# First blocks and tail blocks of the expert bins filled instead of all of them, early output products moved a slot forward, body 0's front a slot later

## What was changed

The 32 transfers that filled all bins in bodies 1 to 3 are gone. One transfer in body 1, slot 0 fills the first 128 rows of each expert's bin. After the last scattered tile's counts are known (body 15, slot 6), the bins' ends are copied to `tail_at`, and eight transfers write 128 rows behind the end of each bin, before the flush reads its first rows. The bins are enlarged by 1024 rows. The choice of blocks keeps the negated head in `head`, which turns the comparisons round, and `left` is now only formed for blocks that exist. In bodies 1 to 4 the output product (`residual_product`) stands in front of slot 1's adjacency groups instead of behind slot 2's groups and front steps. In body 0 the first four front steps stand in slot 7 instead of 6, 6, 7, 7, and one adjacency group moves from slot 6 to slot 7.

```diff
@@ -19,12 +19,12 @@
 MAIN = {-2: EVEN, -1: (0, 1, 1, 0, 0, 1, 0, 0, 5, 1, 0, 1, 1, 1, 1, 0),
-        0: (0, 0, 0, 0, 0, 0, 1, 2, 2, 2, 3, 2, 2, 3, 3, 3),
+        0: (0, 0, 0, 0, 0, 0, 0, 3, 2, 2, 3, 2, 2, 3, 3, 3),
         1: (0, 0, 0, 2, 2, 2, 2, 2, 2, 2, 2, 2, 2, 2, 2, 2),
         2: (0, 0, 2, 2, 2, 2, 2, 2, 2, 2, 2, 2, 2, 2, 2, 2),
         3: (0, 3, 2, 2, 2, 2, 2, 2, 2, 2, 2, 2, 2, 2, 2, 3)}
 LEAD = {0: (4, 3, 3, 3, 3, 3), 1: (4, 3, 2), 2: (3, 3), 3: (4,)}
-FRONT = {0: (6, 6, 7, 7, 8, 8, 9, 10, 11, 12, 12, 13, 14, 15, 15, 15),
+FRONT = {0: (7, 7, 7, 7, 8, 8, 9, 10, 11, 12, 12, 13, 14, 15, 15, 15),
          1: (2, 2, 3, 3, 4, 5, 6, 7, 8, 9, 10, 11, 12, 13, 14, 15),
...
@@ -129,7 +128,7 @@
 
-        bins = nc.dram_tensor("bins", (SPACE, REC), F32)
+        bins = nc.dram_tensor("bins", (SPACE + EXPERTS * P, REC), F32)
         wd_rows = nc.dram_tensor("wd_rows", (EXPERTS, P, 4 * P + P // 2), F32)
...
@@ -173,7 +173,8 @@
         got_late = carve(0, 2 * PICKS * REC).rearrange("p (n j c) -> p n j c", n=2, j=PICKS)
-        wd_late = carve(2304, PICKS * (4 * P + P // 2)).rearrange("p (j n) -> p j n", j=PICKS)
+        spare = carve(4480, REC)
+        wd_late = carve(2080, PICKS * (4 * P + P // 2)).rearrange("p (j n) -> p j n", j=PICKS)
         H3 = carve(4864, 4 * T).rearrange("p (k n) -> p k n", k=4)
...
@@ -250,7 +251,7 @@
         table_in, part_step, part_in = sem("table_in"), sem("part_step"), sem("part_in")
-        zero_in = [sem(f"zero_in{n}") for n in range(AREAS)]
+        zero_in, tail_step, swept = sem("zero_in"), sem("tail_step"), sem("swept")
         start_v, start_a, start_p, start_c = sem("start_v"), sem("start_a"), sem("start_p"), sem("start_c")
...
@@ -357,14 +358,17 @@
 
-            def clear_bins(n):
-
-                area, part = n // PARTS, n % PARTS
-                size = SPACE // AREAS
-                width = size * REC // P // PARTS
-                cells_of = bins.ap()[area * size:(area + 1) * size].rearrange("(p n) c -> p (n c)", p=P)
-                sp.dma_start(cells_of[:, part * width:(part + 1) * width],
-                             nodes[:].rearrange("p j d -> p (j d)")[:, 0:width]).then_inc(zero_in[area], 16)
+            def fill_first_blocks():
+
+                sp.dma_start(bins.ap()[0:EXPERTS * P].rearrange("(p n) c -> p (n c)", p=P),
+                             nodes[:].rearrange("p j d -> p (j d)")[:, 0:EXPERTS * REC]).then_inc(zero_in, 16)
+
+            def fill_behind_tails():
+
+                sp.wait_ge(tail_step, 2)
+                for e in range(EXPERTS):
+                    first = sp.value_load(tail_at[0:1, e:e + 1], min_val=0, max_val=SPACE - 1)
+                    sp.dma_start(bins.ap()[bass.ds(first, P, EXPERTS)], spare).then_inc(swept, 16)
 
...
@@ -396,10 +400,8 @@
                             small_weights()
-                    if i in (1, 2, 3):
-                        k = SLOTS * (i - 1) + s
-                        for n in range(AREAS * PARTS * k // (3 * SLOTS), AREAS * PARTS * (k + 1) // (3 * SLOTS)):
-                            clear_bins(n)
+                    if i == 1 and s == 0:
+                        fill_first_blocks()
                     if i == 3 and s % 2 == 0:
...
@@ -408,8 +410,7 @@
                     if s == 9 and batch:
-                        for n in range(AREAS):
-                            sp.wait_ge(zero_in[n], 16 * PARTS)
+                        sp.wait_ge(zero_in, 16)
                         c.wait(ctrl_step, -4, 10)
...
@@ -419,7 +420,9 @@
                     if s == 13 and i == TILES - 1:
+                        fill_behind_tails()
                         c.wait(scat_in, -1, 16 * BLOCKS)
+                        sp.wait_ge(swept, 16 * EXPERTS)
                         late_rows(0)
...
@@ -464,7 +467,7 @@
             constant(lane[:], [[0, 1]], 0, 1)
-            constant(need[:], [[0, 1]], EXPERTS, EXPERTS)
+            constant(need[:], [[0, 1]], BASE + EXPERTS, EXPERTS)
             constant(offset[:], [[0, EXPERTS], [EXPERTS * P, PICKS]], 0, 0)
...
@@ -490,8 +493,8 @@
                     if scatter and s == 1:
-                        if i - 2 < AREAS:
-                            pool.wait_ge(zero_in[i - 2], 16 * PARTS)
+                        if i == 2:
+                            pool.wait_ge(zero_in, 16)
                         c.wait(dest_step, -2, 5)
...
@@ -856,14 +860,13 @@
 
-                nc.vector.tensor_tensor(cand[:], over_picks(head[:]), offset[:], ALU.add).then_inc(mark, 1)
+                least = float(BASE + EXPERTS * (1 if flush else P))
+                nc.vector.tensor_tensor(cand[:], over_picks(head[:]), offset[:], ALU.subtract).then_inc(mark, 1)
                 after(1)
-                nc.vector.scalar_tensor_tensor(out=has[:], in0=cand[:], scalar=float(EXPERTS * (1 if flush else P)),
-                                               in1=over_picks(tail[:]), op0=ALU.add, op1=ALU.is_le
-                                               ).then_inc(mark, 1)
+                nc.vector.tensor_tensor(has[:], cand[:], over_picks(tail[:]), ALU.add).then_inc(mark, 1)
                 after(2)
-                nc.vector.scalar_tensor_tensor(out=key[:], in0=has[:], scalar=float(BASE), in1=cand[:],
-                                               op0=ALU.mult, op1=ALU.subtract).then_inc(mark, 1)
+                nc.vector.scalar_tensor_tensor(out=key[:], in0=has[:], scalar=least, in1=cand[:],
+                                               op0=ALU.is_ge, op1=ALU.mult).then_inc(mark, 1)
                 after(3)
...
@@ -876,12 +879,13 @@
                 after(7)
-                nc.vector.scalar_tensor_tensor(out=head[:], in0=taken[:], scalar=float(EXPERTS * P), in1=head[:],
+                nc.vector.scalar_tensor_tensor(out=head[:], in0=taken[:], scalar=float(-EXPERTS * P), in1=head[:],
                                                op0=ALU.mult, op1=ALU.add).then_inc(mark, 1)
                 nc.vector.tensor_scalar(row_at[:, r], row_at[:, r], SPACE - 1, None, ALU.bitwise_and
                                         ).then_inc(mark, 1)
                 if flush:
-                    nc.vector.tensor_tensor(left[:], over_picks(tail[:]), cand[:], ALU.subtract).then_inc(mark, 1)
+                    nc.vector.scalar_tensor_tensor(out=left[:], in0=has[:], scalar=least, in1=has[:],
+                                                   op0=ALU.is_ge, op1=ALU.mult).then_inc(mark, 1)
                     nc.vector.tensor_tensor(chosen[:], over_turns(key[:]), best[:, 0:PICKS].unsqueeze(2).broadcast_to(
...
@@ -1064,7 +1068,12 @@
                         destinations(c, -1)
+                        c.wait(dest_step, -1, 5)
+                        nc.vector.tensor_copy(tail_at[:], tail[:]).then_inc(tail_step, 1)
                         c.wait(ctrl_step, -4, 10)
+                        dve.wait_ge(tail_step, 1)
+                        nc.vector.tensor_scalar(tail_at[:], tail_at[:], SPACE - 1, None, ALU.bitwise_and
+                                                ).then_inc(tail_step, 1)
                         choose(0)
...
@@ -1203,6 +1212,10 @@
                 for s in range(SLOTS):
+                    if ffn and s == 1 and i <= 4:
+                        c.wait(y_ready, -1, 1)
+                        c.wait(dest_step, -1, 0)
+                        residual_product()
                     for tile, g in groups_at(i, s):
...
@@ -1228,7 +1241,7 @@
                         product(ps_f[:, 1], [(mean, front_a[:])]).then_inc(var_done, 1)
-                    if ffn and s == 2:
+                    if ffn and s == 2 and i > 4:
                         c.wait(y_ready, -1, 1)
                         c.wait(dest_step, -1, 0)
                         residual_product()

```

More of the change, by code:

```diff
@@ L61, in gnn_mamba_moe @@
     SPACE = EXPERTS * 2048
-    AREAS, PARTS = 4, 8
     assert TILES % 2 == 0 and TILES >= 6 and GROUPS % RING == 0 and GROUP * GROUPS == J
@@ L144, in gnn_mamba_moe @@
         dest = sb("dest", [P, BLOCKS], U32)
+        tail_at = sb("tail_at", [P, EXPERTS], U32)
         offset = sb("offset", [P, EXPERTS, PICKS])
@@ L563, in _ @@
             act.wait_ge(start_a, 2)
-            act.wait_ge(start_v, 11)
+            act.wait_ge(start_v, 12)
             def logit_columns(c, front):
@@ L802, in _ @@
             nc.vector.tensor_copy(tail[:], head[:]).then_inc(start_v, 1)
+            nc.vector.tensor_scalar(head[:], head[:], -1.0, float(BASE), ALU.mult, ALU.add).then_inc(start_v, 1)
             part = J // 8
@@ L833, in _ @@
             nc.vector.tensor_tensor(expo[:, 0], ident[:, 0:EXPERTS], vec("bg", 0, EXPERTS), ALU.mult).then_inc(start_v, 1)
-            dve.wait_ge(start_v, 10)
+            dve.wait_ge(start_v, 11)
             nc.vector.reduce_sum(bg_col[:], expo[:, 0], AX).then_inc(start_v, 1)
@@ L844, in _ @@
                     nc.vector.tensor_tensor(rest, rest, bd_parts[:, n], ALU.subtract).then_inc(part_step, 1)
-            dve.wait_ge(start_v, 11)
+            dve.wait_ge(start_v, 12)
```

(2 more changed lines are left out.)

## The program it belongs to

```python
def reference(x, adj, ...):
    x = x + gnn(layernorm(x), adj, ...)
    x = x + ffn(layernorm(x), ...)
    return x

def gnn(x, adj, ...):
    h = relu(adj @ x @ gcn_w + gcn_b)            # adj is 8192 x 8192, f32
    h = layernorm(h) * ln_g + ln_b
    xz = h @ w_in                                # mamba, 256 channels, 16 states
    xc, z = xz[:, :256], xz[:, 256:]
    u = silu(causal_conv4(xc) + conv_b)
    dbc = u @ w_xp
    dt = softplus(dbc[:, :8] @ w_dt + b_dt)
    B, C = dbc[:, 8:24], dbc[:, 24:]
    state_t = exp(dt * A) * state_t-1 + dt * B * u     # along the 8192 nodes
    y = (state_t @ C + u * D_skip) * silu(z)
    return y @ w_out

def ffn(x, ...):
    H = gelu(x @ W1 + b1)                        # 128 -> 512
    probs = softmax(H @ Wg + bg)                 # 8 experts
    e = argmax(probs)
    return probs[e] * (H @ Wd[e] + bd[e])
```

## Where the time went without the edit

| | |
|---|---|
| time, median of 3 | 1708.79 us (1708.24 to 1717.01) |
| the profiled execution | 1713.96 us, span 1712.2 us |
| VectorE (DVE) busy | 1516.5 us, 89% |
| TensorE (PE) busy | 1426.8 us, 83% |
| ScalarE (ACT) busy | 904.2 us, 53% |
| GpSimd (POOL) busy | 791.5 us, 46% |
| transfers bins<-nodes (clearing) | x32, 516.0 KB each, median 8.5 us to landing, 215.4 to 490.6 us |
| stretch 140 to 230 us | DVE busy 75.84 us, DMA share 0.89 |
| stretch 230 to 323 us | DVE busy 84.18 us, DMA share 0.94 |
| stretch 323 to 414 us | DVE busy 85.68 us, DMA share 0.95 |
| stretch 414 to 510 us | DVE busy 90.04 us, DMA share 0.96 |
| stretch 600 to 700 us | DVE busy 97.23 us, DMA share 0.87 |

### One profiled run, no edit

One profiled execution on the slowest core, in us unless ns is written; L12 is line 12 of the kernel. 1 busy time (PEld: TensorE's weight loads), 2 busy tenths in 40 slices (PEclk: granted clock), 3 DMA queues, 4 the chain that ended last, 5 costly groups with the idle time before them and its releaser, 6 DMA issues. The chain is left out here.

```text
span 1712.2 us, 16034 instructions
## 1 busy us (share of the span) xinstructions
PE 1426.8 (83%) x4115; PEld 668.0 (39%) x4115; DVE 1516.5 (89%) x1931; ACT 904.2 (53%) x1580; POOL 791.5 (46%) x395
## 2 busy tenths in 40 slices
PE   5998888888879998998898989989989894535478
PEld 2433333333334444443343434444444442123244
DVE  8057979999999999999999999999999999998843
ACT  3043536373536647383837465564748384655531
POOL 0013334444544455554555555555555555457532
PEclk9999999999999999999999999999999997676689
DMA  8878989999999898898898898988988885423440
GB/s 311 282 260 311 329 325 338 337 343 382 352 351 314 307 319 300 293 313 281 296 316 296 290 313 287 318 286 303 317 300 305 287 299 190 154 99 137 154 131 15
DMA packets 157805, 476.91 MB, mean 279 GB/s; under 512 B 19693, under 2 KB 41760, under 8 KB 157586
## 3 DMA queue, kind: packets, MB, share of 16 engines
q1 hardware_dynamic: 114098, 324.56, 53.9%
q10 hardware_dynamic: 38560, 139.48, 23.7%
q0 software_dynamic: 5056, 11.87, 1.8%
HBM read 445.75 MB, written 32.97 MB: 280 GB/s over the span
## 5 line engine op out<-in xcount | busy, mean ns | idle before, releaser
L1215 PE MATMUL ps_adj<-ring,nodes 128*128 128x512 f32 x2048 | 962.7, 618 | 108.7 <-DMA ring<-adj 58.3
L503 POOL TENSOR_TENSOR h_c<-hidden,bc_ring 128x1024 f32<-128x1024 f32 x256 | 602.2, 2352 | 841.4 <-DVE inject L1087 641.8
L1004 DVE TENSOR_TENSOR_SCAN hidden<-decay,state,inject 128x512 f32<-128x512 f32 x512 | 627.4, 1267 | 36.4 <-ACT decay L590 13.4
L1215 PEld LDWEIGHTS ps_adj<-ring,nodes 128*128 128x128 f32 x2048 | 393.1, 197 | 625.6 <-issue 458.3
L590 ACT ACTIVATE decay<-dt_sb,negA 128x512 f32<-128x512 f32 x512 | 340.2, 713 | 31.9 <-issue 18.4
L1087 DVE TENSOR_TENSOR inject<-dtu_sb,bc_ring 128x1024 f32<-128x1024 f32 x256 | 314.0, 1227 | 7.1 <-DMA bc_ring<-bc_dram 6.2
L1047 DVE TENSOR_TENSOR y_sum<-y_sum,h_c 128x1024 f32<-128x1024 f32 x224 | 273.6, 1221 | 9.8 <-POOL h_c L503 6.7
L583 ACT COPY state<-hidden 128x2 f32<-128x2 f32 x255 | 49.0, 192 | 415.9 <-DVE hidden L1004 415.3
L480 POOL DMA_INDIRECT out<-o_sb,out_at x68 | 101.5, 1492 | 65.9 <-DVE o_sb L905 51.6
L475 POOL DMA_INDIRECT bins<-rec,dest x60 | 86.8, 1447 | 10.3 <-issue 9.7
L1141 PE MATMUL ps_e<-wd_ring,H 128*128 128x128 f32 x448 | 61.3, 293 | 9.5 <-ACT H L726 9.5
(11 more groups left out here) (202 smaller groups left out, 1273.0 us busy)
## 6 DMA issues: line engine op xcount, KB each, us to landing
ring<-adj SPq DMA_DIRECT2D x512, 512.0 KB, 5.9
bc_ring<-bc_dram ACTq DMA_DIRECT2D x256, 512.0 KB, 6.1
wd_ring<-wd_rows SPq DMA_DIRECT2D x64, 288.0 KB, 3.4
bins<-nodes SPq DMA_DIRECT2D x32, 516.0 KB, 8.5
got<-bins SPq DMA_DIRECT2D x60, 129.0 KB, 3.5
nodes<-x_rows ACTq DMA_DIRECT2D x8, 512.0 KB, 12.1
x_tile<-x_rows SPq DMA_DIRECT2D x16, 256.0 KB, 7.3
wd_rows<-Wd SPq DMA_DIRECT2D x8, 256.0 KB, 8.0
```

The source lines that it names most:

```text
L503: nc.gpsimd.tensor_tensor(h_c[:, s % 2], hidden[:, s % 2], over_halves(bc_ring[:, s % BC_RING, 1]), ALU.mult).then_inc(hc_ready, 1)
L1004: scan = nc.vector.tensor_tensor_scan(hidden[:, s % 2, h], decay[:, s % 2, h], inject[:, h], state[:, h, s:s + 1], ALU.mult, ALU.add)
L1215: last = nc.tensor.matmul(ps_adj[:, 0], nodes[:, m], ring[:, g % RING, m % GROUP], start=(m == 0), stop=(m == J - 1))
```

## Timing with the edit

Change in run time: -0.45%.

The changed kernel takes 1702.66 us (median of 13 executions, 1700.7 to 1705.86) against 1710.91 us for the kernel before, measured beside it (13 executions, 1707.54 to 1717.01): a ratio of 0.9955, 95% interval 0.9943 to 0.9966, so 0.45% or about 8 us faster. The profiled execution has a span of 1704.1 us, before 1712.2 us.

A forecast was written before the change was run, and what follows sets the result against it. VectorE was taken to set the pace from 124 us on, through its idle time in the recurrence. Terms -3 - 3 - 1 + 1 + 1 made about -5 us, giving 1703.5 us, range 1694 to 1710.

The forecast's parts named there:

- body 0: Body 0, front a slot later: 6.01 us decay wait goes, 3.09 us front wait grows by as much; 1 us lost.
- bodies 2 to 4: Waits of about 2.2 us each for the output product's bank go, the delayed front returns most; 3 us gained in all.
- body 1: Earlier output product removes its 10.0 us bank wait, but the front's own chain remains; 3 us gained.
- the end: Eight fills must land before the first late rows are read, and ScalarE is already late; 1 us lost.
- the clears: 16.5 MB of clears leave a stretch with DMA 94 to 96% busy, where VectorE hardly waits for DMA; 1 us gained.

## Looking back

### Why the prediction was right, and where it was not

The prediction said 1703.5 us, about 5 us less than before, most likely within half a per cent. The kernel took 1702.66 us against 1710.91 us. The direction and the range held. Of the terms of the sum, that of body 0 (1 us lost) was right, that of bodies 2 to 4 (3 us gained) about right as a sum but not in its parts, those of body 1 (3 us gained) and of the end (1 us lost) were too large, and that of the clears (1 us gained) was much too small.

That the time came within 1 us of the forecast is in part luck. The forecast started from 1708.79 us, a median of three, and the kernel before took 1710.91 us in 13 executions; the gain was 8.2 us where 5 us was forecast, and the two errors, 2.1 and 3 us, nearly cancel. The 3 us are those of the clears; of the other terms body 1 gave 1.7 us less than forecast, bodies 2 to 4 gave 1.1 us more and the end lost 1 us less, which nearly cancels too.

**The main cause.** The gain is in two parts of nearly the same size, which together make about their sum. Moving the output product alone gave 0.22% (ratio 0.9978, 0.9962 to 0.9994), filling the bins in the new way alone 0.24% (0.9976, 0.9961 to 0.9992), both together 0.55% (0.9945, 0.9925 to 0.9965; 1701.42 us, with 1712.69 us for the kernel before beside it). The third part, body 0's later front, costs about 1 us. The part of the bins is that of the bytes: with 30 transfers of 516 KB put back at their old places, into a tensor that nothing reads, the kernel went from 0.9945 back to 0.9978 (0.9959 to 0.9998). That interval just touches the one of the kernel without them; the firmer comparison is with a kernel timed beside it, which makes all 32 clears, but none in body 3, and came to 0.9925 (0.9905 to 0.9945).

**The term for the clears was mis-sized.** The prediction held that VectorE hardly waits for DMA in the stretch with the clears, and put 1 us on them. That reading is true and the conclusion from it is not. It looked at the waits of the bound engine that name a DMA; the clears act several links further back. They delay the adjacency transfers, so TensorE's groups come late (17.6 us of such waits in 400 to 600 us before, 9.7 us after), so the front's first product is late, ScalarE sits in program order in front of the step that waits for it, and the decay that stands behind that step reaches VectorE late. In the profile VectorE's wait then reads "ACT decay". With the product moved and the clears left, the front's first product of body 4 ran at 505.43 us, 9.4 us behind the gated sum at 496.1 us, and body 4 took 100.3 us; without the clears it ran at 491.50 us, 2.1 us ahead of the gated sum at 493.6 us, and body 4 took 92.7 us. Part of the lateness is TensorE's clock. It had stood idle for 3.18 us in front of the last three groups, the granted clock was then 0.50 (the lower level, 1.2 GHz) for 5.9 us, and their 12 matmuls took 8.45 us, against 5.42 us at a clock of 1.00 without the clears. The rows of the kernel before already showed the result: the decay waits in 100 to 520 us were 8.9 us in three places, the longest 6.0, so 2.9 us in two others, and these, both in body 4, had no term in the sum. By the ratios the term is about 4 us (0.24% of 1712.69 us) alone and between 5 and 6 us (from 0.9978 to 0.9945) on top of the moved product; by the medians it is 5.1 and 7.3 us.

Where the clears stood mattered more than how many there were. With all 32 issued in bodies 1 and 2 instead of 1 to 3, and the product moved, the kernel took 1702.29 us in 6 executions, a ratio of 0.9925 (0.9905 to 0.9945), no worse than without the clears. Two things set body 3 apart. It also carries the expert tables' transfers: in body 3 of before, 407.8 to 502.1 us, the DMA share was 0.98. And the next front stands at slot 0 of body 4, where no slot is left to make up for late groups; the fronts of tiles 2 to 4 have slots 1 or 2. The moved clears show that it is in body 3 that the clears cost time; which of the two makes it so, or whether both must meet, wasn't tried alone. A full DMA by itself isn't enough: with the clears moved the share was 0.98 in body 1 and 1.00 in body 2, and the two bodies were 0.5 us shorter and 2.5 us longer than without clears.

The Trainium skill, "DMA: Bandwidth & Descriptors", in "Issuing engines are not separate DMA queues", states that transfers started by different engines run on the same 16 DMA engines and interleave. The trace agrees: the clears are issued by SyncE and the rows of B and C by ScalarE, and with only the bytes put back VectorE waited 0.69 and 1.13 us for those rows in body 3, where without them it waited for none.

**Body 1: the mechanism was right, the term rather too large.** VectorE waited 10 us here for the output product's bank, and the prediction gave 3 of them back to the earlier product, as the front's own chain would stay. It gave 1.3 us without the clears: body 1 is 101.6 us with the bins' part alone and 100.3 us with the product moved too. The 10 us for the bank became 5.02 us for a decay and 4.83 us for the shift. What failed is that the shift would move forward by the whole 1.95 us of the product and by some relief of the transfers: the product in front of the groups moved the groups back, and TensorE waited 3.01 us for the adjacency ahead of them, so the shift came 31.4 us behind the gated sum (245.74 - 214.35) instead of 32.3 us (243.64 - 211.33), 0.9 us sooner. The size is uncertain. With the clears left in place the moved product made body 1 2.6 us shorter (101.2 to 98.6 us), near the forecast, and there, and with the bytes put back, the shift came 29.8 and 29.6 us behind the gated sum. The latter kernel issues the same 1 MB fill in slot 0, so that the fill is what kept the shift late isn't shown.

**Bodies 2 to 4: the sum was about right, its parts were not.** For the shorter waits for the product's bank the prediction gave 1 us each, 3 in all, on the ground that the front behind the product gives most back. With the product moved on top of the new bins these bodies got 0.5, 3.6 and 0.0 us shorter, 4.1 in all. Body 2 gave back nearly all, in a wait of 2.85 us for the shift. Body 3 gave back nothing: its wait for the bank had been 3.49 us, and once the DMA is relieved no wait replaces it. In body 4 the wait for the bank was already gone without the clears. So 3.6 of the 4.1 us are body 3's, and they rest on one profile without the moved product.

**Body 0: right.** With the front a slot later one us lost was forecast, because the second wait grows by what the first was, and three groups instead of one stand before the front's first product. From ScalarE's copy of the aggregate to VectorE's step of the front it was 12.05 us in both kernels with the later front and 11.10 us in four kernels without, so 0.95 us. That is counted from the copy, which waits for adjacency groups; body 1's gated sum comes 1.5 us later behind the first front (129.1 against 127.6 us), and the other 0.6 us of that lie ahead of the copy, and whether it belongs to the change isn't shown. In the time alone it can't be told from nothing (1.0009, 0.9991 to 1.0027).

**The end: one us was forecast and none was lost.** The eight fills behind the bins' ends are issued from 1564.14 to 1572.38 us, and the first late rows of the bins are read at 1581.46 us, as soon as the last scatter, issued at 1578.00 us, has landed. Behind the last gated sum it is 79.9 us in both, and body 15 is no longer than before (100.9 against 101.5 us).

### What to carry to other kernels

When the bound engine shows no wait for DMA, that doesn't clear the DMA: follow its waits back through the engines that work in program order, and look whether a transfer is late at the other end. Here the background transfers cost by where they stood: in the last stretch before a stage that starts without slack, where the DMA share was 0.98, they cost about 4 to 6 us, and moved into two bodies with a share of 0.98 and 1.00 they cost hardly anything. A late transfer can cost twice, as the wait itself (3.18 us in the case shown) and by TensorE's lower clock in the matmuls behind it (8.45 us instead of 5.42 us). A product moved forward saves the wait for it and delays what now stands behind it; what it brings is the wait less what the chain behind it had in hand.

### What the runs showed that was not expected

One profiled execution isn't the kernel. The kernel with body 0's front alone holds the same instructions as before in bodies 1 to 4, all clears among them, yet its profile shows 97.5, 92.3, 95.6 and 93.3 us for them, 378.7 us in all, where that of before shows 386.9 us. That execution took 1705.38 us, and the median of its kernel is 1713.34 us. So a difference of a few us in one body of two profiles proves little by itself where clears are in play, and the size of each part rests on the medians and ratios over many executions. Without clears the lengths repeated better: the profiles of the changed kernel with and without its part in body 0 show 93.1, 90.5 and 92.7 us for bodies 2 to 4 alike.

What goes with the time of an execution is TensorE's wait for adjacency groups. Over the eight profiled executions, the three with 16.2 to 17.6 us of it in 400 to 600 us took 1709.49 to 1713.96 us, and the five with 6.8 to 11.9 us took 1701.32 to 1705.86 us. Among the five is the one just named, with every clear in body 3 (11.9 us). So the clears needn't make the groups late in every execution.

The executions of one kernel lie far apart, with clears or without: 1704.13 to 1719.71 us (35) and 1700.73 to 1717.38 us (16) for before, 1703.24 to 1717.42 us (12) with the bytes put back, 1701.13 to 1712.84 us (12) with the bins' part alone, 1698.13 to 1710.14 us (10) with the product and the bins, but only 1700.7 to 1705.86 us (13) for the changed kernel. That removing the clears makes the time steadier isn't shown.
